# A fused transformer kernel: root of the group variance one batch later, and another order of VectorE and ScalarE work at the seams of feed-forward and gate

## What was changed

In retention the scaled variance (mean of the squares plus epsilon) is made by ScalarE instead of VectorE, right ahead of its square root, and both stand one batch later, behind the first copy and `keep_heads` of the following step; for the last two batches they stand behind the first copy of the output stage. VectorE's refinement of the root is one block of four instructions instead of five instructions between the masks, and its two sums of squares stand apart. In the second step of the first feed-forward VectorE makes the low parts ahead of a normalisation. At the start of the second feed-forward the low part of x of batch 0 is made inside the output stage ahead of the last addition, and VectorE makes the high part of the first half of batch 0's GELU instead of ScalarE. At the end of the first gate ScalarE copies the values of batch 0 of the second projection, ahead of its scaling of gathered rows. In the last gate's last step the constants and the kept rows of the batch before stand behind the first searches. GpSimd adds the feed-forward's bias of two batches earlier. Renamed semaphores are left out of the diff.

```diff
...
@@ -974,7 +974,8 @@
                         if r == 0 and isinstance(b, int) and b == 0:
                             act.wait_ge(scales_set, 1)
                         wait(act, y_done, n - 1)
-                        gelu_high(b, p, 0)
+                        if not (r == 1 and isinstance(b, int) and b == 0):
+                            gelu_high(b, p, 0)
                         gelu(b, p, 2)
                         gelu(b, p, 3)
                     else:
@@ -982,6 +983,8 @@
                     if following(b) and not (isinstance(b, int) and b == 0):
                         parts(b + (l * NB + 1), 1 - p)
                     if present(b):
+                        if r == 1 and isinstance(b, int) and b == 0:
+                            act.wait_ge(hh_done, NB * 2 + 1 + START)
                         gelu_high(b, p, 1)
                 if r == 1:
 
@@ -997,6 +1000,11 @@
                 nc.scalar.activation(ropes[:, b % ROPE_BUFS, :, 1:3, :], turn1[:, b % 2].rearrange("q w c t -> q c w t"),
                                      ACT.Copy).then_inc(high_done, 1)
 
+            def keep_first_values():
+
+                act.wait_ge(vg_done, NB + 1)
+                nc.scalar.activation(vout[:, tiles(0), :], bank(5, TT, D), ACT.Copy).then_inc(vg_kept, 1)
+
             def project(r):
                 l = NORM_OF["project", r]
 
@@ -1019,7 +1027,7 @@
                     nc.scalar.activation(dst[:, tiles(b), :], bank(4 if r == 0 and b == 0 else 5, TT, D), func).then_inc(vg_kept, 1)
 
                 def step(b, p):
-                    if present(b):
+                    if present(b) and not (r == 1 and b == 0):
                         keep(vout, ACT.Copy, b, b if r == 0 else b * 2 + NB)
                     if following(b) and not (r == 1 and b == 0):
                         keep_turned(b + (l * NB + 1), 1 - p)
@@ -1108,7 +1116,9 @@
                     nc.scalar.activation(ysq[:, j], turned_heads, ACT.Square).then_inc(heads_kept, 1)
 
                 def root_of_variance(b):
-                    act.wait_ge(variance_step, b * 3 + 3)
+                    act.wait_ge(variance_summed, b * 2 + 2)
+                    nc.scalar.activation(gve, gvar, ACT.Copy, bias=LN_EPS, scale=1.0 / HD).then_inc(variance_kept, 1)
+                    act.wait_ge(variance_kept, b + 1)
                     nc.scalar.activation(groot, gve, ACT.Sqrt).then_inc(rooted, 1)
 
                 def step(b, p, h):
@@ -1117,6 +1127,8 @@
                     if preceding(b):
                         keep_heads(b - 1, 1 - p, 3, 1)
                     if present(b):
+                        if not isinstance(b, int) or b >= 2:
+                            root_of_variance(b - 2)
                         past(b, 1)
                         if isinstance(b, int) and b == 0:
                             high(1, NB - 1)
@@ -1133,10 +1145,10 @@
                         keep_heads(b, p, 2, 1)
                     else:
                         first_keep_out(1)
-                    if preceding(b):
+                        root_of_variance(b - 2)
                         root_of_variance(b - 1)
 
-                pipeline(act, step)
+                pipeline_by_two(act, step, lead=2)
 
             def output(r):
                 if r == 0:
@@ -1191,10 +1203,14 @@
                                     keep_turned(b + (l * NB + 1), 1 - p)
                                 else:
                                     keep_next("gate", r)
-                                if preceding(b):
+                                if preceding(b) and not last_of_all(b, r):
                                     keeping(b - 1, 1 - p)
+                        if last_of_all(b, r):
+                            keeping(b - 1, 1 - p)
                         if after_next(b):
                             normalise(b + 2, p)
+                        if last_of_gate(b) and r == 0:
+                            keep_first_values()
                         if preceding(b):
                             scale_rows(b - 1, 1 - p)
                     else:
@@ -1392,6 +1408,12 @@
                     V.scalar_tensor_tensor(out=hl[:, p, fs, :], in0=hf[:, p, fs, :], scalar=sc(H_SCALE), in1=hh[:, p, fs, :],
                                            op0=ALU.mult, op1=ALU.subtract).then_inc(hl_done, 1)
 
+                def first_high():
+
+                    dve.wait_ge(y_done, NB + START)
+                    dve.wait_ge(gelu_done, NB * 4 + 2)
+                    V.tensor_scalar(hh[:, 0, 0:FT // 2, :], hf[:, 0, 0:FT // 2, :], sc(H_SCALE), None, ALU.mult).then_inc(hh_done, 1)
+
                 def add(b, p):
                     n = b + r * NB
                     dve.wait_ge(y_done, n + 1 + START)
@@ -1402,8 +1424,6 @@
 
                 if r == 0:
                     first_setup(low)
-                else:
-                    low(0, 0)
 
                 def step(b, p, h):
                     first = isinstance(b, int) and b == 0
@@ -1421,17 +1441,23 @@
                         moments(norm_l, norm_b, p)
                     if first and r == 1:
                         low(1, 1)
+                    if first and r == 1:
+                        first_high()
                     if present(b) and not (first and r == 0):
                         gelu_low(b, p, 0)
                     if first and r == 0:
                         quantize_w2(2)
                         quantize_w2(3)
                         gelu_low(b, p, 1)
+                    early_low = r == 0 and isinstance(b, int) and b == 1
+                    if early_low:
+                        low(b + 1, 1 - p)
+                        gelu_low(b, p, 1)
                     for norm_l, norm_b in ahead:
                         normalise(norm_l, norm_b, p)
-                    if following(b) and not first:
+                    if following(b) and not first and not early_low:
                         low(b + 1, 1 - p)
-                    if present(b) and not (first and r == 0):
+                    if present(b) and not (first and r == 0) and not early_low:
                         gelu_low(b, p, 1)
                     if not present(b):
                         kept_norm(l + 1, 2, 0)
@@ -1576,51 +1602,41 @@
                     V.tensor_tensor(probs[:, q % 2, :, :, 0:P], units,
                                     causal.unsqueeze(1).unsqueeze(1).to_broadcast([P, TT, 4, P]), ALU.mult).then_inc(masked, 1)
 
-                def variance(b):
-                    for j in range(TT):
-                        dve.wait_ge(heads_kept, b * 2 + (j + 1) + START)
-                        V.tensor_reduce(gvar[:, j], ysq[:, j], AX.X, ALU.add).then_inc(variance_step, 1)
-                    dve.wait_ge(variance_step, b * 3 + 2)
-                    V.tensor_scalar(gve, gvar, 1.0 / HD, LN_EPS, ALU.mult, ALU.add).then_inc(variance_step, 1)
-
-                def refine(b, p, part_of):
-
-
-
-                    if part_of == 0:
-                        dve.wait_ge(rooted, b + 1)
-                        V.reciprocal(ginv, groot).then_inc(root_step, 1)
-                    elif part_of == 1:
-                        dve.wait_ge(root_step, b * 4 + 1)
-                        V.tensor_tensor(gfix, gve, ginv, ALU.mult).then_inc(root_step, 1)
-                    elif part_of == 2:
-                        dve.wait_ge(root_step, b * 4 + 2)
-                        V.tensor_tensor(gfix, gfix, ginv, ALU.mult).then_inc(root_step, 1)
-                    elif part_of == 3:
-                        dve.wait_ge(root_step, b * 4 + 3)
-                        V.tensor_scalar(gfix, gfix, -0.5, 1.5, ALU.mult, ALU.add).then_inc(root_step, 1)
-                    else:
-
-                        wait_apart(dve, gated, b)
-                        dve.wait_ge(root_step, b * 4 + 4)
-                        V.tensor_tensor(grstd[:, p], ginv, gfix, ALU.mult).then_inc(group_rstd_ready, 1)
+                def variance(b, j):
+                    dve.wait_ge(heads_kept, b * 2 + (j + 1) + START)
+                    V.tensor_reduce(gvar[:, j], ysq[:, j], AX.X, ALU.add).then_inc(variance_summed, 1)
+
+                def refine(b, p):
+
+
+
+                    dve.wait_ge(rooted, b + 1)
+                    V.reciprocal(ginv, groot).then_inc(root_step, 1)
+                    dve.wait_ge(root_step, b * 3 + 1)
+                    V.tensor_tensor(gfix, gve, ginv, ALU.mult).then_inc(root_step, 1)
+                    dve.wait_ge(root_step, b * 3 + 2)
+                    V.scalar_tensor_tensor(out=gfix, in0=gfix, scalar=-0.5, in1=ginv, op0=ALU.mult, op1=ALU.mult).then_inc(root_step, 1)
+
+                    wait_apart(dve, gated, b)
+                    dve.wait_ge(root_step, b * 3 + 3)
+                    V.scalar_tensor_tensor(out=grstd[:, p], in0=gfix, scalar=1.5, in1=ginv,
+                                           op0=ALU.add, op1=ALU.mult).then_inc(group_rstd_ready, 1)
 
                 def step(b, p, h):
```

(40 more changed lines are left out.)

## The computation

```python
x = L0_attn_x                                            # (8, 256, 256)
x = x + 0.5 * _L0_ffn_ref(_layernorm(x), w1, b1, w2, b2)  # ternary weights, exact GELU, 1024 hidden
x = x + _L0_attn_ref(_layernorm(x), w_qkv, w_proj)        # 16 heads of 16, RoPE
x = x + 0.5 * _L0_ffn_ref(_layernorm(x), w1, b1, w2, b2)
x = x + 0.5 * _L1_ffn_ref(_layernorm(x), gate_w, gate_b, vector_pool)   # argmax of 626 scores, row of a table
x = x + _L1_attn_ref(_layernorm(x), w_qkv, w_g, w_proj, gn_weight, gn_bias)
x = x + 0.5 * _L1_ffn_ref(_layernorm(x), gate_w, gate_b, vector_pool)
...
def _L1_attn_ref(...):                                   # retention
    ...
    scores = jnp.einsum('bhtd,bhsd->bhts', q, k) * D ** (-0.5)
    scores = scores * mask[None]
    y = jnp.einsum('bhts,bhsd->bhtd', scores, v)
    yg = y.transpose(0, 2, 1, 3).reshape(B * T, H, D)
    mu = jnp.mean(yg, axis=-1, keepdims=True)
    var = jnp.var(yg, axis=-1, keepdims=True)
    yn = (yg - mu) / jnp.sqrt(var + EPS)
    yn = yn.reshape(B * T, C) * gn_weight[None] + gn_bias[None]
    out = jax.nn.silu(x @ w_g) * yn
    return out @ w_proj
```

## The kernel as it stood

| | before |
|---|---|
| median of 3 runs (lowest to highest) | 592.25 us (591.99 to 592.87) |
| the profiled execution: its time, its span | 595.48 us, 593.4 us |
| TensorE matmul busy | 534.3 us (90%), 4616 instructions |
| VectorE busy | 449.6 us (76%), 976 instructions |
| ScalarE busy | 360.0 us (61%), 626 instructions |
| GpSimd busy | 239.7 us (40%), 283 instructions |
| mean granted TensorE clock | 0.988 of full |
| granted clock from 30 to 40 us, and from 390 to 400 us | 0.83 in each, with TensorE busy 6.99 and 9.12 us |
| TensorE busy from 480 to 490 and from 490 to 500 us (retention) | 8.63 and 8.82 us, VectorE 8.03 and 8.08 us |

### Its profile

One profiled execution on the slowest core, in us unless ns is written; L12 is line 12 of the kernel. 1 busy time (PEld: TensorE's weight loads), 2 busy tenths in 40 slices (PEclk: granted clock), 3 DMA queues, 4 the chain that ended last, 5 costly groups with the idle time before them and its releaser, 6 DMA issues. The chain is left out here.

```text
span 593.4 us, 12826 instructions
## 1 busy us (share of the span) xinstructions
PE 534.3 (90%) x4616; PEld 395.7 (67%) x4616; DVE 449.6 (76%) x976; ACT 360.0 (61%) x626; POOL 239.7 (40%) x283
## 2 busy tenths in 40 slices
PE   2979989999899999989899999989999998789992
PEld 1768878776444444467788866768887666577661
DVE  5968887879888886165888789947656877766985
ACT  4657743444677778824877558754437666523883
POOL 2134333465443112202322137734434475561674
PEclk9989999999999999999999999989999999999997
DMA  7700000756600000001000001104556000010233
GB/s 250 262 0 1 1 1 23 190 149 159 196 3 2 2 1 2 1 6 63 1 0 1 2 18 54 49 24 125 145 134 165 3 2 1 3 43 2 71 98 115
DMA packets 41732, 35.12 MB, mean 59 GB/s; under 512 B 3408, under 2 KB 38608, under 8 KB 41680
## 3 DMA queue, kind: packets, MB, share of 16 engines
q1 hardware_dynamic: 40144, 30.22, 18.0%
q0 software_dynamic: 1536, 4.20, 2.4%
HBM read 15.53 MB, written 2.10 MB: 30 GB/s over the span
## 5 line engine op out<-in xcount | busy, mean ns | idle before, releaser
L1450 DVE TENSOR_REDUCE mx<-ps 128x2 f32<-128x512 f32 x128 | 81.7, 684 | 8.5 <-PE ps L586 7.6
L1060 ACT ACTIVATE work<-ps,small 128x1024 f32<-128x1024 f32 x64 | 71.1, 1116 | 23.9 <-PE ps L726 23.2
L689 PE MATMUL ps<-work,vaug 128*32 128x256 f32 (+1 forms) x1024 | 68.1, 361 | 6.6 <-DVE vouts L1548 5.2
L540 PE MATMUL ps<-late 128*128 128x256 f16 x512 | 62.1, 282 | 7.2 <-DVE late L1383 4.4
L1752 POOL TENSOR_TENSOR rstd<-ve,powers 128x2 f32<-128x2 f32 x24 | 18.4, 765 | 121.8 <-DVE ve L1344 121.8
L955 ACT ACTIVATE stacks<-ps,b1s 128x256 f32<-128x256 f32 x128 | 51.3, 469 | 24.5 <-PE ps L540 21.6
L560 PE MATMUL ps<-late,stacks 128*128 128x256 f16 x512 | 60.9, 273 | 4.9 <-DVE stacks L1392 4.9
L540 PEld LDWEIGHTS ps<-late 128*128 128x128 f16 x512 | 50.9, 102 | 17.2 <-issue 9.6
L609 PE MATMUL ps<-turned_x,wqk 128*128 128x256 f32 x256 | 60.7, 382 | 0.8 <-ACT turned_x L937 0.7
L1392 DVE SCALAR_TENSOR_TENSOR stacks<-stacks,small 128x1024 f16<-128x1024 f32 x32 | 48.8, 1526 | 16.3 <-ACT stacks L963 16.1
L560 PEld LDWEIGHTS ps<-late,stacks 128*128 128x128 f16 x512 | 49.8, 98 | 11.4 <-issue 5.9
(11 more groups left out here) (157 smaller groups left out, 1173.9 us busy)
## 6 DMA issues: line engine op xcount, KB each, us to landing
stacks<-ropes SPq DMA_DIRECT2D x128, 128.0 KB, 2.8
table<-in_c_tables SPq DMA_DIRECT2D x4, 512.0 KB, 7.9
out_x<-x SPq DMA_DIRECT2D x7, 256.0 KB, 2.1
x<-in_L_attn_x SPq DMA_DIRECT2D x1, 1536.0 KB, 13.2
wqkv<-in_L_attn_w_qkv SPq DMA_DIRECT2D x2, 768.0 KB, 6.9
stacks<-in_w1T SPq DMA_DIRECT2D x2, 512.0 KB, 5.5
stacks<-in_w2T SPq DMA_DIRECT2D x1, 1024.0 KB, 8.6
vouts<-in_gatewT SPq DMA_DIRECT2D x1, 626.0 KB, 4.0
```

What stands on the lines that cost most here:

```text
L540: m = nc.tensor.matmul(bank(1 + q, 2, T)[:, f2, :], w1q[:, k, ft * P:(ft + 1) * P], xx[:, p, k, :], start=(i == 0), stop=(i == 2 * KT - 1))
L689: m = nc.tensor.matmul(to[32 * g:32 * g + 32, cols], vaug[:, p, j, h, :], rhs, start=(j == 0), stop=(j == TT - 1), tile_position=(0, 32 * g))
L1060: nc.scalar.activation(probs[:, q % 2, j], ps[:, 2 + 2 * j:4 + 2 * j, :].rearrange("p a (b n) -> p (a b) n", b=2), ACT.Exp, scale=sc(S_SCA ...
L1450: V.tensor_reduce(mx[:, p, j, 8 * e + pair:8 * e + pair + 2], bank(base + e, 2, T), AX.X, ALU.max).then_inc(max_done, 1)
```

## Timing with the edit

The kernel now needs 1.1% less time.

| | before | with the change |
|---|---|---|
| median (lowest to highest), 6 runs each | 592.64 us (591.99 to 596.17) | 586.65 us (584.86 to 589.23) |
| ratio, 95% interval | | 0.989 [0.9856, 0.9925] |
| profiled execution: time, span | 595.48 us, 593.4 us | 585.03 us, 583.2 us |
| VectorE busy | 449.6 us, 976 instructions | 442.6 us, 961 instructions |
| ScalarE busy | 360.0 us, 626 instructions | 360.7 us, 633 instructions |

The kernel became about 6 us faster; the forecast was 581.2 us, so about half of the forecast gain came. The median lies at the upper end of the forecast range of 577.5 to 586.5 us, 0.15 us above it. The granted clock fell twice in the middle of the profile of before and once in that of the change.

What follows compares the result with a forecast made beforehand. TensorE, busy 90% of the span, was taken to bound the kernel, so only its idle pieces could be won: 4.6 + 2.3 + 1.4 + 1.2 + 2.0 + 0.3 - 0.7 = 11.1 us, giving 581.2 us, range 577.5 to 586.5.

Steps and rivals of the forecast that it cites:

- The wait in retention: Retention: TensorE's idle time before the turn of the heads, five steps, goes and VectorE does not replace it; 4.6 us gained.
- The price at the end of retention: Output stage entry: the last two roots stand behind its 0.60 us copy and delay the third fetch; minus 0.7 us.
- The rival that was named: Retention and output stage: the delayed root starves GpSimd's gating, about 1.5 us for each of eight batches; 594 us, slower 0.02.
- The first feed-forward: TensorE's 3.01 us wait for the low part, behind a normalisation moved back; about 0.7 us stays, 2.3 us gained.
- The second feed-forward: Its start: 1.43 us removed by the earlier low part, and 1.2 of 1.40 us as ScalarE loses one conversion.
- The second projection: TensorE's 1.99 us wait goes, as the copy moves into a stretch in which ScalarE waits for a DMA.
- The last gate: Last gate: 0.3 us gained at most, since gathers lead there.
- The clock: Granted clock, 0.83 in the two stretches with the longest waits: if it stays up, one or two us more come back.

## Looking back

### Why the prediction held its direction and missed half of the gain

The main cause of the measured outcome: all of the 6 us come from the seams of feed-forward, projection and gate, and the retention part of the change brings nothing, since the 5.42 us that it saves in retention are lost again in the output stage behind it (+5.46 us). With the retention part alone the kernel took 592.68 us, a ratio of 0.9994 [0.9973, 1.0016]; with everything but that part it took 585.67 us, 0.9874 [0.9851, 0.9897]. With one instruction pair of the retention part moved, the square root of batch 6 and the variance ahead of it, the whole change took 581.08 us, 0.9792 [0.9765, 0.9819]. That this is the forecast of 581.2 us almost to the tenth is in part luck, as two more of its terms, those of the first feed-forward and the second projection, didn't come out as they were argued.

**The wait in retention: right.** The prediction took TensorE's waits for the kept heads, 4.6 us in five steps, as the gain, and said that VectorE would not take their place. Those waits are gone, and retention became 5.42 us shorter, in the profile of the change and in that of its retention part alone. In time the gain came once the root of batch 6 was back in its place: 581.08 us against 585.67 without the retention part, 4.6 us.

**The price at the end of retention: the step that failed.** The prediction said that the last two roots now stand behind the 0.60 us copy of the output stage, and took off 0.7 us. It looked at what had been put ahead of the root, and not at where the root had stood: at the end of the step before, so the root of batch 6 moved past the turned heads of batch 7 as well. Counted from the first output matmul the root came 4.23 us later and GpSimd's gating of batch 6 3.73 us later. The gating itself isn't needed for some microseconds; but the refinement of batch 7 waits for its end, and the copy of the third batch stands behind that refinement in VectorE's program. TensorE's wait went from 1.12 to 4.90 us, 3.78 more, and a turn and eight matmuls behind it took 0.87 and 3.40 us instead of 0.66 and 1.89 us, 1.72 more at the lower clock: 5.5 us where 0.7 had been put. With the root of batch 6 back in its regular place the wait was 1.14 us, the matmuls took 1.89 us and the output stage 20.37 us, against 20.35 before the change; nothing in retention was lost by it.

**The rival that was named** was that the one-batch delay would starve GpSimd's gating in every batch, 594 us (eight times 1.5 us on top of the forecast make 593.2). It did not: the gating came later in one place only, at the entry of the output stage, where the root of batch 6 stood behind the turned heads of batch 7 and the first copy of that stage.

**The first feed-forward: the right size for the wrong reason.** The prediction gave 2.3 us to a low part that VectorE would make ahead of a normalisation, and left 0.7 us of TensorE's wait of 3.01. TensorE did start the third batch 2.26 us earlier, 0.34 of it already there at its first matmul, but the wait itself fell to 2.20 us only: TensorE also came to it 1.45 us earlier. That the sizes agree is luck. VectorE's order there did not change: its second step runs inside a loop, where the batch number is a register, and the new condition asks for a plain integer 1. The gain is GpSimd's. Its bias used to overlap two of VectorE's instructions, which took 1.50 and 1.65 us; moved ahead of the root it misses them, and they take 0.48 and 0.81 us, 1.86 us less. With GpSimd's order put back, 1.50 and 1.65 us and the wait of 3.01 us returned while VectorE's code was the new one. What this part is worth in time is not settled: with GpSimd's order back the kernel took 587.57 us, the change beside it 586.85.
The Trainium skill (SBUF — State Buffer, "SBUF: two separate sides") says that VectorE and GpSimd share a port pair by an exclusive lock, which a VectorE instruction takes in a 2-port mode or, against a GpSimd instruction that reads SBUF, with two SBUF inputs, and that the later one is blocked until the first is done. With that rule the trace agrees if VectorE's instruction ran in such a mode, which no row shows: it began 0.19 us after GpSimd's 1.41 us bias, ended 0.28 us after it and took 1.02 us longer than alone.

**The second feed-forward: right.** 1.43 us were expected at its start, 1.55 came; of the next wait, 1.40 us, 1.2 were expected, 0.94 came off it, and the stage is 1.13 us shorter.

**The second projection: half of the term.** The wait of 1.99 us for the copied values was counted whole, since the copy would move into a stretch in which ScalarE waits for a DMA; that stretch is in the trace of before, 3.69 us ahead of the scaling of the gathered rows. The wait is gone, but TensorE's next wait, for the turned x of the second batch, grew from 0.69 to 1.58 us: ScalarE scales the gathered rows and x ahead of a table load of 1.28 us, as before, and that chain moved by less than TensorE did. The net is 1.10 us. The stage became 2.58 us shorter in the two profiles because the clock had fallen there in that of before: eight matmuls took 2.90 instead of 1.89 us and four turns 1.06 instead of 0.60, 1.47 us. It had fallen there with the retention part alone too, where the stage took 63.36 us; of the six profiles with the other edits one shows the fall (62.38 us, the others 60.44 to 60.62).

**The last gate: not shown.** 0.3 us at most were expected. The gate and the end took 52.77 us before and 51.68 with the change, but 51.95 with the change run again, and 51.97 both with the retention part alone, which leaves the gate as it was, and with everything but that part, which has the gate's new order. Such a difference is not told from the spread between executions.

**The clock.** The prediction hoped for one or two microseconds if it stayed up. In the first feed-forward it did: 32 matmuls took 5.33 us before and 3.67 with the change. In the output stage the longer wait brought a new fall, which cost 1.72 us and so took back as much as the first feed-forward had won by the clock. The level also differs from one execution to the next: those of the change had a mean granted clock of 0.984 to 0.992, and took 589.23 us at the lowest and 584.86 at the highest. In the profile with the root of batch 6 in place the clock fell at the start of the second projection, behind a wait of 1.93 us, and not in two of the change, behind 1.58 and 1.86 us. So two single profiles, here 10.2 us apart, mustn't be read as the gain.
The Trainium skill (TensorE: Matmul & The Clock Gate, Part 1) says that the gate knows two levels only, 1.2 and 2.4 GHz. By that rule, the trace agrees: in the run of the retention part alone five microseconds of the output stage ran at a granted clock of 0.50, and shares such as 0.83 are means over stretches that contain both.

### What to carry to other kernels

When work in a pipelined loop is put one step later, look at the last step first: compare where the last two items stood and where they stand, measured from the first instruction of the next stage, not from what now stands ahead of them, and follow them through every semaphore and through the program order of each engine to the one that bounds. Check that a change that asks for a fixed step number acts at all where that step runs in a hardware loop; the order of the instructions in the trace shows it. Put each stage's length, before and after, in a table: a gain in one and a loss in the next of nearly the same size is easily missed in the total.

### What the runs showed of the hardware

- A small VectorE instruction (128x32) took 0.19 us alone and 1.14 or 0.92 us while GpSimd worked on 128x512 tiles, and a 128x512 scaling 1.50 us instead of 0.48. An order on GpSimd, which was busy 41% of the span, moved TensorE by 2 us in the profiles.
- The granted clock fell in the output stage in each of the five profiles in which TensorE had waited 3.25 to 4.90 us there, and in none of the three in which its longest wait was 1.1 to 1.2 us; in the first feed-forward it fell in the three profiles with a wait of 3.01 us and in none of the five with one of 2.2 us. The longest wait alone doesn't decide it: in the second projection the clock fell behind waits of 1.91, 1.93 and 1.99 us.
